# A two-layer graph convolution: unscaled rows and a factor column in the first gather table

## The edit

Rows of the first table are now 516 elements wide (`RW = D + 4`). The first 512 hold max(x - mean, 0), stored tile group by tile group while the histogram still runs; the extra columns hold the factor 1/sqrt(veps * deg), written by a DMA of 16 bytes a row after the histogram. A gather of the first layer brings 516 elements, and the factor is applied where the row is split (ScalarE's two copies, VectorE's subtraction) or, for the six whole slots, in the one-hot matrix that VectorE builds. In both layers the one-hots of the whole slots are built within their own chunk, not one chunk ahead. Eight of the 50 tiles are normalised by VectorE. The histogram takes 25 steps of 32 columns, where it took 50 of 16, with its one-hot padded to 128 columns. The order check and the chunk bases move behind the histogram, and the scales of a chunk are loaded beside its own rows by the sync queue.

```diff
+    XG = (0, 2) + tuple(range(5, NT + 1, 5))
+    DVE_TILES = (4, 14, 19, 24, 29, 39, 44, 49)
+    RW = D + 4
-    HC = EC // NT
+    HC = 32
...
+            edge_slots(src, idx_all, s_idx)
+            for g in range(1, NG):
+                t0, t1 = XG[g] if g > 1 else 0, XG[g + 1]
+                sp.wait_ge(s_ha, sum(t not in DVE_TILES for t in range(t1)))
...
+                    sp.dma_start(table_rows[n0:n1, t0:t1, 0:D], nodes[n0:n1, t0:t1, :]).then_inc(s_tab, 16)
+            sp.wait_ge(s_factor, 1)
...
+                    sp.dma_start(table_rows[n0:n1, :, D:RW], factors[n0:n1, :, :]).then_inc(s_factor_out, 16)
             edge_slots(dst, dst_slots, s_dsts)
-            edge_slots(src, idx_all, s_idx)
             sp.wait_ge(s_scales, 1)
...
-            for h in range(NH):
-                sp.wait_ge(s_ha, 3 * (h + 1))
-                sp.wait_ge(s_hd, 2 * (h + 1))
...
-                    sp.dma_start(table_rows[n0:n1, h * XH:(h + 1) * XH, :],
-                                 nodes[n0:n1, h * XH:(h + 1) * XH, :]).then_inc(s_tab, 16)
...
-                        out=rows[u][:, c, :], out_offset=None, in_=table[L][:, :],
+                        out=rows[u][:, c, 0:RW if L == 0 else D], out_offset=None, in_=table[L][:, :],
...
-            pool.wait_ge(s_tab, 2 * 16 * NH)
+            pool.wait_ge(s_tab, 2 * 16 * (NG - 1))
+            pool.wait_ge(s_factor_out, 32)
...
+            def row_relus(g):
+                for t in act_tiles(g):
+                    nc.scalar.activation(nodes[:, t, :], nodes[:, t, :], ACT.Relu, bias=col(nmean, t)).then_inc(s_ha, 1)
...
+            def round_row(L, to, u, c):
+                if L == 0:
+                    return nc.scalar.activation(to, rows[u][:, c, 0:D], ACT.Copy, scale=rows[u][:, c, D:D + 1])
+                return nc.scalar.copy(to, rows[u][:, c, 0:D])
...
-                    nc.scalar.copy(high_ps[a % NB][:, :].bitcast(F32R), rows[u][:, c, :]).then_inc(s_hips, 1)
+                    round_row(L, high_ps[a % NB][:, :].bitcast(F32R), u, c).then_inc(s_hips, 1)
...
-                    nc.scalar.copy(high[a % NBUF], rows[u][:, c, :]).then_inc(s_high, 1)
+                    round_row(L, high[a % NBUF], u, c).then_inc(s_high, 1)
...
+            def full_hots(L, i, u, h, which):
...
+                        if L == 0:
+                            dve.wait_ge(s_gath[u][c], 16 * (use_no(L, u, h, c) + 1))
+                            nc.vector.tensor_scalar(hot_of(u, c), iota_f[:, :], loc_now[:, u, c:c + 1],
+                                                    rows[u][:, c, D:D + 1], ALU.is_equal, ALU.mult).then_inc(s_full, 1)
...
+                    nc.vector.scalar_tensor_tensor(out=low[a % NBUF], in0=rows[u][:, c, 0:D],
+                                                   scalar=rows[u][:, c, D:D + 1], in1=high_ps[a % NB][:, :],
+                                                   op0=ALU.mult, op1=ALU.subtract).then_inc(s_low, 1)
...
                     lows(0, 4)
+                    full_hots(L, i, u, h, (4, 5))
                     if at_least(i, 2):
```

More of the change, by code:

```diff
@@ L65, in gnn_kernel @@
     NS = len(SPLIT)
+    FULL = tuple(c for c in range(SLOTS) if c not in SPLIT)
     NBUF = 9
@@ L68, in gnn_kernel @@
     SPLIT_LAST = tuple(c for c in SPLIT if c < SLOTS_LAST)
[L69 removed]
+    NSC = 6
     GW = 5
@@ L73, in gnn_kernel @@
     TILE_MUL = -(-2**TILE_SHIFT // NT)
-    assert NT * TR == N and NT == GJ * NG and NT == XH * NH and GJ % XH == 0 and EP * EC == E and HC * NT == EC
-    assert HC % 2 == 0 and NT % 2 == 0 and NC % 2 == 1 and NS % NB == 0 and SLOTS % GW == 0
+    assert NT * TR == N and EP * EC == E and HC * HT == EC and HC % 2 == 0 and HT % 2 == 1
+    assert NC % 2 == 1 and NS % NB == 0 and SLOTS % GW == 0
     assert (NC - 2) * STRIDE + CAP < E and E - CAP_LAST < (NC - 2) * STRIDE + CAP and STATIC * (NC - 2) + P >= N - LAST
@@ L81, in gnn_kernel @@
             assert int(near) >> TILE_SHIFT == node // NT and near < 2**31
-    table = [nc.dram_tensor(f"table{n}", [N, D], F32, kind="Internal").ap() for n in range(2)]
-    node_scales = nc.dram_tensor("node_scales", [N, 4], F32, kind="Internal").ap()
+    table = [nc.dram_tensor(f"table{n}", [N, w], F32, kind="Internal").ap() for n, w in enumerate((RW, D))]
+    node_scales = nc.dram_tensor("node_scales", [N, NSC], F32, kind="Internal").ap()
     ctx = ExitStack()
@@ L92, in sem @@
             return ctx.enter_context(nc.semaphore(name))
-        arena = sb("arena", [P, NT * D])
-        nodes = arena[0:TR, :].rearrange("p (t n) -> p t n", n=D)
+        at_rooms = 2 * SLOTS * RW
+        ROOMS = 2 * KC + 4 + 2 + 2 + 3
+        arena = sb("arena", [P, at_rooms + ROOMS * D + RW])
+        nodes = arena[0:TR, 0:NT * D].rearrange("p (t n) -> p t n", n=D)
         def room(first, count):
[L99 to L104, removed]
+            return arena[:, at_rooms + first * D:at_rooms + (first + count) * D].rearrange("p (c n) -> p c n", n=D)
+        rows = [arena[:, u * SLOTS * RW:(u + 1) * SLOTS * RW].rearrange("p (c n) -> p c n", n=RW) for u in range(2)]
+        weights_2 = [room(k * KC, KC) for k in range(2)]
+        bias1, bias2, gam, bet = [room(2 * KC + n, 1)[:, 0, :] for n in range(4)]
+        at_own = 2 * KC + 4
         own = [room(at_own + u, 1)[:, 0, :] for u in range(2)]
@@ L107, in gnn_kernel @@
         stage, txs, txT = [room(at_own + 4 + n, 1)[:, 0, :] for n in range(3)]
-        gen_rows = room(at_own + 7, 1)[0:EP, 0, :]
-        assert at_own + 8 <= NT
+        gen_rows = arena[0:EP, at_rooms + ROOMS * D:]
+        assert at_own + 7 == ROOMS and at_rooms + ROOMS * D + RW >= NT * D
         high = [sb(f"high{a}", [P, D], F32R)[:, :] for a in range(NBUF)]
         low = [sb(f"low{a}", [P, D], F32R)[:, :] for a in range(NBUF)]
-        hots = sb("hots", [P, 2 * SLOTS * P], F32R)
-        weights_1 = [sb(f"w0{k}", [P, KC, D]) for k in range(2)]
+        hots = sb("hots", [P, 2 * NS * P], F32R)
+        hots_full = sb("hots_full", [P, 2 * (SLOTS - NS) * P])
+        w_all = sb("w_all", [P, 2 * KC * D])
+        weights_1 = [w_all[:, k * KC * D:(k + 1) * KC * D].rearrange("p (k n) -> p k n", n=D) for k in range(2)]
         weights = [weights_1, weights_2]
@@ L126, in gnn_kernel @@
         dst_f = sb("dst_f", [EP, EC])
[L127 to L130, removed]
+        work = sb("work", [P, 5, D])
+        node_vec = sb("node_vec", [TR, 11, NT])
+        scal_all = sb("scal_all", [TR, NT, NSC])
+        factors = sb("factors", [TR, NT, RW - D])
+        scal = sb("scal", [P, NC * NSC])
         ones = sb("ones", [P, 1])
@@ L151, in gnn_kernel @@
         ownT, sloped = [work[:, 0, :], work[:, 1, :]], work[:, 2, :]
[L153 to L167, removed]
+        (row_sum, nmean, row_ssq, row_veps, deg1, veps_deg, sqrt_veps_deg, row_std, sqdeg, hasdeg, neg_dinv) = [
+            node_vec[:, n, :] for n in range(11)]
+        dinv, rstd = scal_all[:, :, 2], scal_all[:, :, 1]
+        rhot = w_all[0:EP, 0:P * HC].bitcast(BF16).rearrange("p (u g n c) -> p u g n c", u=2, n=P, c=2)
+        work_e = work[0:EP, :, :].rearrange("p a b -> p (a b)")
+        at_ids = NT * HC
+        qhot = work_e[:, 0:at_ids].bitcast(BF16).rearrange("p (u g n c) -> p u g n c", u=2, n=NT, c=2)
+        r_b = work_e[:, at_ids:at_ids + EC // 2].bitcast(BF16)
+        q_b = work_e[:, at_ids + EC // 2:at_ids + EC].bitcast(BF16)
+        junk = hots_full[0:TR, :].bitcast(BF16)[:, 0:5 * D].rearrange("p (j n) -> p j n", n=D)
+        at_iota = 5 * D // 2
+        iota_n = hots_full[0:EP, at_iota:at_iota + TR].bitcast(BF16).rearrange("p (n c) -> p n c", c=2)
+        scratch = work_e[:, 0:EC]
+        tmp1 = scratch.bitcast(I32)
+        sortcmp = scratch
+        assert 2 * P * HC // 2 <= 2 * KC * D and at_ids + EC <= 5 * D and at_iota + TR <= 2 * (SLOTS - NS) * P
         dst_i = dst_f[:, :].bitcast(I32)
@@ L180, in gnn_kernel @@
         s_setup = sem("setup_steps")
-        s_x = [sem(f"x_in{h}") for h in range(NH)]
+        s_x = [sem(f"x_in{g}") for g in range(NG)]
         s_sums, s_mean, s_ssq = sem("row_sums_ready"), sem("mean_ready"), sem("row_squares_ready")
-        s_var, s_std, s_rstd = sem("var_ready"), sem("std_ready"), sem("rstd_ready")
+        s_ln = sem("vector_norm_steps")
         s_hhot, s_hist = sem("hist_hots_ready"), sem("hist_hots_used")
@@ L204, in gnn_kernel @@
         s_t1, s_txT = sem("txT_in_psum"), sem("txT_ready")
-        s_own = [sem(f"own_rows_in{u}") for u in range(2)]
-        s_scal, s_scal2 = sem("first_scales_in"), sem("last_scales_in")
+        s_own = [sem(f"own_rows_and_scales_in{u}") for u in range(2)]
         s_t2, s_ownT = sem("ownT_in_psum"), sem("ownT_ready")
@@ L261, in hot_of @@
         def hot_of(u, c):
-            return hots[:, (u * SLOTS + c) * P:(u * SLOTS + c + 1) * P]
+            if c in SPLIT:
+                n = u * NS + SPLIT.index(c)
+                return hots[:, n * P:(n + 1) * P]
+            n = u * (SLOTS - NS) + FULL.index(c)
```

(174 more changed lines are left out.)

112 lines of the change are left out of this document (43 added, 69 removed).

## What the kernel has to compute

```python
h = max(layernorm(x), 0)
deg = segment_sum(1, src);  dinv = where(deg > 0, rsqrt(max(deg, 1)), 0)
norm = -dinv[src] * dinv[dst]
prop(h) = segment_sum(h[src] * norm[:, None], dst)
h1 = h @ W1_0 + prop(h) @ W1_1 + b1
h1 = layer_norm(h1, gamma, beta);  h1 = where(h1 >= 0, h1, 0.01 * h1)
out = x + (h1 @ W2_0 + prop(h1) @ W2_1 + b2)
```

## Where the time went without the edit

| what | value |
|---|---|
| median of 3 runs | 2211.29 us (2208.43 to 2213.67) |
| the profiled execution | 2211.45 us |
| its span in the profile | 2209.8 us |
| granted TensorE clock, mean | 0.987 |
| busy: PE / VectorE / ScalarE / GpSimd | 89% / 62% / 61% / 69% of the span |
| chain that ended last, by engine | PE 34%, POOL 27%, issue 14%, DMA 12%, ACT 7%, DVE 3% |
| indirect gathers | 1582, 950 ns mean on POOL |

### Profiler output for the unedited kernel

The page is one execution under the profiler, slowest core; times in us unless marked ns, Lnnn a source line. Parts: engine busy times, 40 slices in busy tenths (PEclk is TensorE's granted clock), DMA queues, the critical chain, the costliest instruction groups (busy, mean ns, idle before and its releaser), DMA issues.

```text
span 2209.8 us, 34238 instructions
## 1 busy us (share of the span) xinstructions
PE 1974.3 (89%) x6620; PEld 1083.8 (49%) x6620; DVE 1363.3 (62%) x3378; ACT 1354.0 (61%) x2673; POOL 1517.9 (69%) x1616
## 2 busy tenths in 40 slices
PE   7906999999999999999996899999999999999998
PEld 7803544444444444544443454554444455454554
DVE  8834666666677666676664555555555555555553
ACT  5735666666666666666663666666666666666664
POOL 0027777777777777777773777777777777777773
PEclk9999999999999999999998999999999999999999
DMA  9497777777777777777774788888888888888884
GB/s 214 49 295 243 238 236 235 237 238 237 237 237 237 235 236 237 237 238 237 238 229 140 240 252 251 252 250 248 249 251 250 250 249 252 252 253 251 253 252 144
DMA packets 189339, 517.07 MB, mean 234 GB/s; under 512 B 48804, under 2 KB 48929, under 8 KB 186811
## 3 DMA queue, kind: packets, MB, share of 16 engines
q0 software_dynamic: 127424, 414.87, 62.6%
q1 hardware_dynamic: 57748, 101.44, 14.6%
q10 hardware_dynamic: 4138, 0.46, 0.2%
HBM read 476.16 MB, written 40.49 MB: 234 GB/s over the span
## 4 chain that ended last, share of the span: by engine, by line
PE 34%; POOL 27%; issue 14%; DMA 12%; ACT 7%; DVE 3%; ACTq 2%; POOLq 0%; DVEq 0%; SPq 0%
POOL arena L387 27%; PE ps L917 14%; DMA arena<-table,idx_now 11%; PE ps L1008 9%; PE ps L1003 3%; PE ps L1005 3%; PE ps L924 3%; ACT high L510 3%; PE ps L912 2%; ACT ps L508 2%; ACTq L491 1%; DVE w L693 1%; ACT arena L517 1%; DVE ps L831 1%; ACT arena L485 1%
## 5 line engine op out<-in xcount | busy, mean ns | idle before, releaser
L387 POOL DMA_INDIRECT arena<-table,idx_now x1582 | 1502.4, 950 | 512.9 <-issue 473.3
L795 DVE TENSOR_TENSOR low<-arena,ps 128x512 fp32r<-128x512 f32 x952 | 643.3, 685 | 769.2 <-ACT ps L508 710.3
L508 ACT CAST ps<-arena 128x512 fp32r<-128x512 f32 x952 | 560.4, 589 | 554.6 <-DMA arena<-table,idx_now 540.8
L1008 PE MATMUL ps<-arena,hots 128*128 128x512 f32 x1260 | 615.5, 598 | 0.0
L510 ACT CAST high<-arena 128x512 fp32r<-128x512 f32 x952 | 586.2, 616 | 0.0
L1003 PE MATMUL ps<-high,hots 128*128 128x512 f32 x952 | 516.6, 543 | 20.5 <-ACT high L510 20.3
L1005 PE MATMUL ps<-low,hots 128*128 128x512 f32 x952 | 377.9, 397 | 0.0
L788 DVE TENSOR_SCALAR hots<-iota_f,loc_now 128x128 fp32r<-128x128 f32 x1582 | 357.5, 302 | 3.7
L1008 PEld LDWEIGHTS ps<-arena,hots 128*128 128x128 f32 x1260 | 224.9, 192 | 160.4 <-issue 140.2
L917 PE MATMUL ps<-arena 128*128 128x512 f32 x424 | 206.3, 632 | 63.0 <-ACT arena L523 63.0
L912 PE MATMUL ps<-ident,arena 128*128 128x128 f32 x848 | 131.3, 278 | 130.5 <-DMA arena<-table 67.8
(11 more groups left out here) (105 smaller groups left out, 1034.4 us busy)
## 6 DMA issues: line engine op xcount, KB each, us to landing
arena<-table SPq DMA_DIRECT2D x106, 256.0 KB, 3.9
arena<-table,idx_now POOLq DMA_INDIRECT x1582, 3.8
arena<-in_x_dram SPq DMA_DIRECT2D x53, 256.0 KB, 5.9
table<-arena SPq DMA_DIRECT2D x52, 256.0 KB, 3.5
out_dram<-arena SPq DMA_DIRECT2D x52, 256.0 KB
arena<-in_x_dram SPq DMA_DIRECT2D x10, 1120.0 KB
table<-arena SPq DMA_DIRECT2D x10, 1120.0 KB
w<-in_L_gnn_W_dram SPq DMA_DIRECT2D x2, 1024.0 KB, 12.3
```

The costliest lines, as they stand in the source:

```text
L387: nc.gpsimd.indirect_dma_start(out=rows[u][:, c, :], out_offset=None, in_=table[L][:, :], in_offset=bass.IndirectOffsetOnAxis(ap=idx_now[: ...
L508: nc.scalar.copy(high_ps[a % NB][:, :].bitcast(F32R), rows[u][:, c, :]).then_inc(s_hips, 1)
L795: nc.vector.tensor_tensor(low[a % NBUF], rows[u][:, c, :], high_ps[a % NB][:, :], ALU.subtract).then_inc(s_low, 1)
L1008: last = nc.tensor.matmul(tx_ps[u][:, :], hot.bitcast(F32), rows[u][:, c, :], start=c == 0, stop=c == slots_of(i) - 1)
```

## Measured

The edit saved 2.4% of the run time.

The changed kernel takes 2158.27 us (median of 8 runs, 2155.55 to 2161.24) against 2211.05 us for the kernel before, measured beside it. The ratio is 0.9762, with a 95% interval of 0.9751 to 0.9773: 52.8 us less. The profiled execution took 2159.42 us, with a span of 2157.6 us.

The account below looks back on a forecast made before the run. It took a serial prologue to delay the first gather and GpSimd's gathers to pace the layer afterwards. 2211 less 45 for the earlier start, plus 10 for ScalarE, gave about 2176; it predicted 2174 us, 2150 to 2206.

Parts of the forecast that it names:

- The store of the table can move under the histogram, and that is the gain: Prologue: unscaled rows need no degree, so their ReLU and store move under the histogram; first gather about 50 us sooner.
- The histogram ends where it did, near 105 us: Prologue: VectorE takes in eight tiles but loses the order check and bases, so the histogram still ends near 105 us.
- Behind the histogram stand some 10 us, and the first gather goes out near 117 us: Prologue: square root, reciprocal and a store of 6250 16-byte pieces take some 10 us, an estimate; first gather near 117 us.
- TensorE follows at 135 us: Prologue: destination list and weights queue behind the factor store, so TensorE starts at some 135 us, 40 us sooner.
- Four more elements in a row leave the pace of 1.25 us a gather: Layers: GpSimd sets the pace at 1.25 us a gather, 18.8 us a chunk of 15; wider rows should leave that.
- The scaled copies overrun ScalarE's slack and cost 10 us: First layer: 18 scaled copies cost ScalarE 1.8 to 3.5 us more a chunk; 0.2 us lost over 53 chunks, 10 us.
- the high end: ScalarE copies: upper estimate of up to 0.2 us more each, from the prologue's ReLU at 799 ns against the copies' 589.
- the way to the other side: Scaled copies overrun ScalarE's slack by 1 us a chunk, 53 us against some 45 won, ending near 2219 us; slower 0.11.
- The second layer should not move: Second layer: its time was forecast to stay unchanged.
- the ScalarE term: First layer: the 10 us added to the sum for scaled copies, 0.2 us a chunk lost over 53 chunks.

## Afterwards

### Why the prediction had the right direction, and where its steps failed

The main cause of the 52.8 us is that the first gather goes out 48.5 us sooner, at 121.8 us instead of 170.3, and that two layers paced by GpSimd then run through at the same length. Two holds had to go for that. The first was the store of the scaled rows behind the histogram: with that store alone put back behind the histogram, the changed kernel took 2188.9 us, 30.6 more. The second was a pair of loops of small loads, in which GpSimd and ScalarE fetched the chunks' scales before the first gather: with the loops alone put back, the changed kernel took 2207.4 us, 49.1 more, and with them alone taken out of the kernel before, that took 2195.5 us, 15.0 less. The two costs don't add up, since the first gather waits for whichever hold ends later. Counted along one way, the loops' removal gives 15.0 us, the early store 30.6, and the 6.6 us between 2195.5 and 2188.9 are the rest of the change, which no run separates.

- *The store of the table can move under the histogram, and that is the gain.* Right, for the larger part. The prediction took the store to be what held the first gather in the kernel before. It was not: the table was complete at 158.4 us, the gather went out at 170.3, and in between ScalarE and GpSimd were each issuing a scale load every 1.3 to 1.5 us. The prediction did not name these loads at all. With the loops put back the change gained only 3 us. So it is in part luck that the forecast of the start came near: the change removed a hold that the prediction had not seen.
- *The histogram ends where it did, near 105 us.* Wrong: it ended at 94.6 us, with VectorE busy throughout. This did not carry over. With the histogram's matmuls at their old cost it ended 3.8 us later, and the kernel took 2159.1 us against 2158.3. Against the kernel before, where it ended at 106.7 us, the other 8 us are not separated.
- *Behind the histogram stand some 10 us, and the first gather goes out near 117 us.* The time was off by 5 us only, at 121.8, but the step had the wait wrong and a term too small: 27 us lie between the histogram's end and the gather. About 10 of them pass while the factors, ready at 95.9 us, wait in the sync queue for the row stores, a wait that the prediction did not name, and 16 pass from the start of the store of 6250 pieces of 16 bytes to the gather. The 10 us that were put for the square root, the reciprocal and that store had no row behind them. That the row stores freed the queue at 105.7 us, about when the histogram was forecast to end, is a coincidence, so that only the larger store showed in the result.
- *TensorE follows at 135 us.* It was 141 us. Behind the factors in the sync queue come the destinations, the scales' store, the weights and the first own rows, and last the first chunk's scales, whose load took 12 us. It cost next to nothing: the first 62 gathers went out in 77.0 us, 1.26 us each.
- *Four more elements in a row leave the pace of 1.25 us a gather.* Right: 560 gathers in 700 us against 558, and 990.0 us for the first layer against 991.6.
- *The scaled copies overrun ScalarE's slack and cost 10 us.* This is the step that failed in the sum. A scaled copy took 95 ns more (684 ns against 589), so 18 of them take 1.7 us a chunk, just under the 1.8 to 3.5 us that was allowed; the slack of 3.1 us a chunk was larger. ScalarE's wait for gathers fell from 114.0 to 30.4 us in 37 chunks: some 63 us of that are the copies, and some 22 went to longer waits for VectorE's statistics (104.0 us against 81.7). So 0.8 us a chunk was left, and with the copies made plain again the kernel took 2158.1 us, the same. The term of 10 us measured nothing. The ReLU that was taken as the high end reads two operands from tiles, scale and bias, where the copies read one; and the way to the other side, 1 us a chunk over the slack, stood above the prediction's own bounds (3.5 against 3.1).
- *The second layer should not move.* Right: 989.1 us against 990.3.

The Trainium skill says in "ScalarE: Activation LUTs", section "What ACT_TABLE_LOAD costs", that each pointer operand, a scale or bias read from a [128,1] column of a tile, adds about 93 ns to an activation. The trace agrees: 95 ns for one operand here, and 93 ns between the ReLU with two and with one (799 and 706 ns).

In all, the forecast of 2174 us missed the measured time by 16 us, and the sum behind it, 2176, by 18; no reason was given for the 2 us between the two. Of the 18, 10 are the ScalarE term and 3.5 the start of the gathers: 45 us won were put in the sum, between the 50 forecast for the gathers and the 40 for TensorE, and 48.5 came, as the gathers set the time. The rest is small: the work behind the last gather took 24.8 us instead of 27.6, and no run here isolated that.

### What to carry to other kernels

Before moving a transfer off the path, look at what released the instruction that waited, not at the transfer that seems to end last: a second hold a few microseconds behind the first can take nearly all of the gain. Loops of many small loads cost by the load, 1.5 us each on GpSimd here, so it pays to spread them over the queue that has time. A transfer that is moved earlier also waits for what stands ahead of it in its queue: here the rows waited for a load of 17 us. Longer work on an engine that waits for a paced producer can be free while there is wait left: here 84 of ScalarE's 114 us of wait went, at no cost. No run used up all of it.

### What the runs showed of the hardware

Padding the histogram's one-hot weights from 125 to 128 columns took the mean weight load from 223 to 119 ns, with all else equal; the groups of the changed kernel, against those of the run with 125 columns, are:

```profile
L973 PE MATMUL ps<-work,w_all 125*128 125x50 bf16 x800 | 37.9, 219 | 53.4 <-DVE work L724 53.4
L973 PEld LDWEIGHTS ps<-work,w_all 125*128 125x128 bf16 x800 | 34.5, 119 | 56.8 <-DVE work L724 56.8
```

TensorE's busy time for the 800 matmuls fell from 87.8 to 37.9 us at the same granted clock (1.00, that is 2.4 GHz, in both from 20 to 90 us). The Trainium skill's "TensorE: Matmul & The Clock Gate", section "Weight-path perf modes — Fast Weight Load (FWL) and DoubleRow", states that fast weight load is on when the number of weights is 128 and the type is not FP32; by that rule the bf16 loads of 128 columns take it and those of 125 do not, and the trace agrees, with 119 ns against 223.

The store of the factors moved only 100,000 bytes (6250 pieces of 16) and took 11.6 us of the sync queue, beside some 1.3 MB of rows still landing, and 16 us until the gather behind it went out. The 12.8 MB of rows in pieces of 2048 bytes took 39.7 us of the queue when they were stored by themselves behind the histogram. The gather's cost on GpSimd did not depend on the row's width: a median of 946 ns with rows of 2064 bytes as with 2048.
